# First attention of an eight-core two-layer block: softmax totals from a column of ones in the values, diagonal-only masks, two heads to one VectorE instruction

### What does this kernel compute?

```python
qkv = jnp.einsum('btc,oc->bto', x, w_attn)
q, k, v = jnp.split(qkv, 3, axis=-1)          # then 32 heads of 32
q = _apply_rope(q, cos, sin); k = _apply_rope(k, cos, sin)
scores = jnp.einsum('bhqd,bhkd->bhqk', q, k) / jnp.sqrt(jnp.asarray(hd, x.dtype))
scores = jnp.where(causal, scores, jnp.asarray(-jnp.inf, x.dtype))
attn = jax.nn.softmax(scores, axis=-1)
y = jnp.einsum('bhqk,bhkd->bhqd', attn, v)
aqkv = jnp.einsum('btc,oc->bto', prefix, w_attn)      # prefix: 10 rows
_, ak, av = jnp.split(aqkv, 3, axis=-1)
ascores = jnp.einsum('bhqd,xhkd->bhqk', q, ak) / jnp.sqrt(jnp.asarray(C, x.dtype))
ascores = gating[0] * jax.nn.softmax(ascores.astype(jnp.float32), axis=-1).astype(q.dtype)
y = y + jnp.einsum('bhqk,xhkd->bhqd', ascores, av)
return jnp.einsum('btc,oc->bto', y, w_proj)
```

### What does the change do?

The totals of the softmax no longer come from ScalarE. The values get a 33rd column of ones per head (zeros in the low part), so that the product with the values also gives the total; the prefix values get such columns too, with their operands filled to 128 partitions. The mask is added to the 128 diagonal columns alone, in an instruction of its own over two heads, and one reduction over the two heads takes the maxima of all columns. The low parts of two heads are made by one instruction, in the slot in which the second was made before. The division takes one multiplication for the unit and prefix parts together, and the sum over the prefix probabilities is gone.

```diff
         LIN, SC, OB = m.ps[0:2], m.ps[2:6], m.ps[6:8]
-        Y, YP, YT = (slice(n * P, (n + 1) * P) for n in range(3))
+        pair = lambda u: m.psum[:, 2 + u % 4:4 + u % 4, :]
+
+        HS, HV = HD + 1, HD + 2
+        Y, YP, YT = slice(0, G * HS), slice(G * HS, 2 * G * HS), slice(2 * G * HS, 2 * G * HS + P)
+        both = lambda w: OB[w % 2][:, 0:2 * G * HS].rearrange("p (z g n) -> p z g n", z=2, g=G)
...
         qkT_h, qkT_l = sb("qkT_h", [P, 2, 2, T], F16), sb("qkT_l", [P, 2, 2, T], F16)
-        v_h, v_l = sb("v_h", [P, 3, TT, P], F16), sb("v_l", [P, 3, TT, P], F16)
+        v_h, v_l = sb("v_h", [P, 3, TT, G, HV], F16), sb("v_l", [P, 3, TT, G, HV], F16)
         qk = sb("qk", [P, 2, 2 * P], F32)
...
         cos, sin = sb("cos", [P, TT, 2, HD], F32), sb("sin", [P, TT, 2, HD], F32)
-        bias = sb("bias", [P, T], F32)
+        mask = sb("mask", [P, P], F32)
         bm, gate = sb("bm", [P, G], F32), sb("gate", [P, 1], F32)
+        pm = sb("pm", [P, G], F32)
         akv = sb("akv", [P, 2, NPRE], F32)
...
         akz_h, akz_l = sb("akz_h", [P, 2, GP], F16), sb("akz_l", [P, 2, GP], F16)
-        avz_h, avz_l = sb("avz_h", [GP, 2, P], F16), sb("avz_l", [GP, 2, P], F16)
+        avz_h, avz_l = sb("avz_h", [P, 2, G, HS], F16), sb("avz_l", [P, 2, G, HS], F16)
         RING = 6
...
         probs, probsT = sb("probs", [P, RING, 2 * T], F16), sb("probsT", [P, RING, 2 * T], F16)
-        tot, rc = sb("tot", [P, 2 * TT, 2, G], F32), sb("rc", [P, 2, 2, G], F32)
+        rc = sb("rc", [P, 2, 2, G], F32)
         anm, aprobs = sb("anm", [P, TT * G], F32), sb("aprobs", [P, TT, GP], F32)
-        apT_h, apT_l = sb("apT_h", [GP, 2, TT, P], F16), sb("apT_l", [GP, 2, TT, P], F16)
-        y = sb("y", [P, 2, P], F32)
+        apT_h, apT_l = sb("apT_h", [P, 2, TT, P], F16), sb("apT_l", [P, 2, TT, P], F16)
+        y, yz = sb("y", [P, 2, P], F32), sb("yz", [P, 2, P], F32)
...
         turned = [sem(f"turned{n}") for n in range(RING)]
         at_ready, at_hi, at_lo, ap_done = sem("at_ready"), sem("at_hi"), sem("at_lo"), sem("ap_done")
...
                     n = key_len(u)
-                    sp.wait_ge(exp_lo, u + 1)
+                    sp.wait_ge(exp_lo, u // 2 + 1)
                     wait(sp, av_done, u - RING + 1)
...
                     sp.dma_start(x_at(n), d["xT"][:, t, k, :]).then_inc(xT_in[n], 16)
-                for dst, src in ((m.ident, d["c_ident"]), (bias, d["c_mask"]), (bm, d["c_bm"])):
-                    sp.dma_start(dst[:, :], src).then_inc(const_in, 16)
+                for dst, src in ((m.ident[:, :], d["c_ident"]), (mask[:, :], d["c_mask"]), (bm[:, :], d["c_bm"]), (pm[:, :], d["c_pm"])):
+                    sp.dma_start(dst, src).then_inc(const_in, 16)
                 sp.dma_start(pre[:, :, :], d["preT"]).then_inc(const_in, 16)
...
                         pe.wait_ge(qkt_lo, 2 * (g + 1))
-                    wait(pe, exp_lo, u - 2)
+                    wait(pe, exp_lo, u // 2 - 1)
                     for p in range(3):
...
                         wait(pe, yt_lo, w - 1)
+                    if u == 0:
+                        pe.wait_ge(filled, 6)
                     pe.wait_ge(turned[u % RING], 16 * (u // RING + 1))
...
                         hi, lo = (probsT[:, u % RING, n * P:(n + 1) * P] for n in (c, last + c))
-                        mm = three(OB[w % 2][:, j * HD:(j + 1) * HD], hi, lo,
-                                   v_h[:, g % 3, c, j * HD:(j + 1) * HD], v_l[:, g % 3, c, j * HD:(j + 1) * HD],
+                        mm = three(OB[w % 2][:, j * HS:(j + 1) * HS], hi, lo,
+                                   v_h[:, g % 3, c, j, 0:HS], v_l[:, g % 3, c, j, 0:HS],
                                    c == 0, c == last - 1)
...
                     if n == 1 and k == 0:
-                        pe.wait_ge(exp_lo, UNITS - 2)
+                        pe.wait_ge(exp_lo, UNITS // 2 - 1)
                     pe.wait_ge(yt_lo, TT * k + n + 1)
...
                     pe.wait_ge(at_lo, g + 1)
-                    three(OB[w % 2][:, YP], apT_h[:, g % 2, w % TT, :], apT_l[:, g % 2, w % TT, :], avz_h[:, g % 2, :], avz_l[:, g % 2, :],
-                          True, True).then_inc(ap_done, 1)
+                    if w == 0:
+                        pe.wait_ge(ones_in, 2)
+                    zh, zl = (a[:, g % 2, :, :].rearrange("p g n -> p (g n)") for a in (avz_h, avz_l))
+                    three(OB[w % 2][:, YP], apT_h[:, g % 2, w % TT, :], apT_l[:, g % 2, w % TT, :], zh, zl, True, True).then_inc(ap_done, 1)
...
                         if s == QK_AT[0]:
-                            pe.wait_ge(const_in, 16 * 7)
+                            pe.wait_ge(const_in, 16 * 8)
                         turn_qk(*part)
...
                     act.activation(qk[:, t % 2, :], LIN[t % 2][:, 0:2 * P], ACT.Copy, scale=1 / WS).then_inc(lin_evac, 1)
-                    act.activation(v_h[:, lg % 3, t, :], LIN[t % 2][:, 2 * P:QKV], ACT.Copy, scale=1 / WS).then_inc(lin_evac, 1)
+                    act.activation(v_h[:, lg % 3, t, :, 0:HD], LIN[t % 2][:, 2 * P:QKV].rearrange("p (g n) -> p g n", g=G), ACT.Copy, scale=1 / WS)\
+                        .then_inc(lin_evac, 1)
...
                     if (u := unit(s, EXP)) is not None:
-                        n, w = key_len(u), u // G
-                        act.wait_ge(biased, u + 1)
+                        n = key_len(u)
+                        act.wait_ge(peaked, u // 2 + 1)
                         if u >= RING:
...
                         shift = nmax[:, u % RING:u % RING + 1]
-                        act.activation(probs[:, u % RING, 0:n], SC[u % 4][:, 0:n], ACT.Exp, bias=shift, scale=-1.0).then_inc(exp_hi, 1)
-                        act.activation(SC[u % 4][:, 0:n], SC[u % 4][:, 0:n], ACT.Exp, bias=shift,
-                                       scale=-1.0, accum_out=tot[:, w % (2 * TT), 0, u % G:u % G + 1]).then_inc(exp_done, 1)
+                        act.activation(probs[:, u % RING, 0:n], SC[u % 4][:, 0:n], ACT.Exp, bias=shift).then_inc(exp_hi, 1)
+                        act.activation(SC[u % 4][:, 0:n], SC[u % 4][:, 0:n], ACT.Exp, bias=shift).then_inc(exp_done, 1)
                     for part in finished(s - 1):
...
                         wait(act, ap_done, TT * (g - 1))
-                        act.activation(apT_h[:, g % 2, :, :], LIN[0][0:GP, :].rearrange("p (w n) -> p w n", w=TT), ACT.Copy)\
+                        if g == 0:
+                            act.wait_ge(filled, 6)
+                        act.activation(apT_h[0:GP, g % 2, :, :], LIN[0][0:GP, :].rearrange("p (w n) -> p w n", w=TT), ACT.Copy)\
                             .then_inc(at_hi, 1)
...
-                def biased_scores(u):
-                    n = key_len(u)
-                    dve.wait_ge(s_ready, u + 1)
-                    wait(dve, exp_done, u - RING + 1)
-                    dve.sem_inc(waited, 1)
-                    dve.tensor_tensor_reduce(SC[u % 4][:, 0:n], SC[u % 4][:, 0:n], bias[:, T - n:T], -1.0, BIG,
-                                             ALU.add, ALU.min, nmax[:, u % RING:u % RING + 1]).then_inc(biased, 1)
+                def peaks(u):
+
+                    n, at = key_len(u), slice(u % RING, u % RING + 2)
+                    diagonal = pair(u)[:, :, n - P:n]
+                    dve.wait_ge(s_ready, u + 2)
+                    dve.tensor_tensor(diagonal, diagonal, mask[:, :].unsqueeze(1).broadcast_to([P, 2, P]), ALU.add).then_inc(waited, 1)
+                    dve.wait_ge(waited, u // 2 + 1)
+                    wait(dve, exp_done, u - RING + 2)
+                    dve.tensor_reduce(nmax[:, at], pair(u)[:, :, 0:n], AX.X, ALU.max, negate=True).then_inc(peaked, 1)
+
+                def probs_lo(u):
+
+                    n, at = key_len(u), slice(u % RING, u % RING + 2)
+                    dve.wait_ge(exp_done, u + 2)
+                    split_lo(dve, probs[:, at, n:2 * n], pair(u)[:, :, 0:n], 1.0, probs[:, at, 0:n]).then_inc(exp_lo, 1)
                 def normalise(w):
-                    i, base = w % 2, 3 * w
-                    four = lambda a: a.rearrange("p (g n) -> p g n", g=G)
-                    over = lambda z: rc[:, i, z, :].unsqueeze(2).broadcast_to([P, G, HD])
-                    dve.wait_ge(as_sum, w // TT + 1)
+                    i, base = w % 2, 2 * w
                     dve.wait_ge(av_done, G * (w + 1))
...
                     wait(dve, yt_ready, w - 1)
-                    dve.reciprocal(rc[:, i, :, :], tot[:, w % (2 * TT), :, :]).then_inc(o_step, 1)
+                    dve.reciprocal(rc[:, i, :, :], both(w)[:, :, :, HD]).then_inc(o_step, 1)
                     dve.wait_ge(o_step, base + 1)
-                    dve.tensor_tensor(four(OB[i][:, Y]), four(OB[i][:, Y]), over(0), ALU.mult).then_inc(o_step, 1)
-                    dve.tensor_tensor(four(y[:, i, :]), four(OB[i][:, YP]), over(1), ALU.mult).then_inc(o_step, 1)
-                    dve.wait_ge(o_step, base + 3)
```

(55 more changed lines are left out.)

### What did one profiled run look like?

How to read it: one execution, slowest core, us unless ns; L and a number is a source line. 1 busy time by engine, 2 the same in 40 slices (tenths; PEclk the granted TensorE clock), 3 DMA queues, 4 the chain that set the end, 5 groups by cost and what they waited for, 6 DMA issues and landing times. The chain is left out here.

```text
span 594.0 us, 13157 instructions; the slowest of 8 cores (578.1 to 594.0 us)
## 1 busy us (share of the span) xinstructions
PE 517.2 (87%) x4798; PEld 314.7 (53%) x4798; DVE 442.8 (75%) x1124; ACT 339.7 (57%) x814; POOL 245.0 (41%) x320
## 2 busy tenths in 40 slices
PE   3878789999999999987988999989969896998972
PEld 1443545555555556543544555555856674894430
DVE  2657959898989897968757888786358796775665
ACT  3558769797979797767515321331249893666120
POOL 0473857778787875220000022123337750405200
PEclk9997979999999999997999999999998899789978
DMA  8866999998988967976914160000399903359300
GB/s 207 257 157 133 167 171 150 198 168 178 176 173 170 203 123 150 219 124 126 189 46 151 34 250 1 2 1 0 133 361 255 314 4 132 154 213 212 73 0 35
DMA packets 101552, 86.29 MB, mean 145 GB/s; under 512 B 90096, under 2 KB 91504, under 8 KB 99952
## 3 DMA queue, kind: packets, MB, share of 16 engines
q1 hardware_dynamic: 98832, 72.47, 52.3%
q0 software_dynamic: 2464, 12.85, 8.9%
q10 hardware_dynamic: 192, 0.13, 0.1%
HBM read 66.29 MB, written 0.52 MB: 112 GB/s over the span
## 5 line engine op out<-in xcount | busy, mean ns | idle before, releaser
L318 PE MATMUL bank<-wb_h,xT 128*128 128x384 f16 x512 | 151.3, 341 | 12.5 <-DVE wb_l L76 10.6
L531 ACT ACTIVATE a_probs<-bank,a_nmax 128x128 f16<-128x128 f32 (+3 forms) x128 | 68.5, 535 | 33.6 <-DVE a_nmax L573 27.8
L318 PE MATMUL bank<-wb_l,xT 128*128 128x384 f16 x256 | 87.2, 341 | 0.0
L573 DVE CUSTOM_DVE_ANT_0 bank<-bank,a_bias 128x128 f32<-128x128 f32 (+3 forms) x128 | 60.5, 511 | 23.5 <-PE bank L361 20.0
L318 PEld LDWEIGHTS bank<-wb_h,xT 128*128 128x128 f16 x512 | 51.4, 100 | 48.9 <-DVE wb_l L76 12.7
L532 ACT ACTIVATE bank<-bank,a_nmax 128x128 f32<-128x128 f32 (+3 forms) x128 | 65.4, 511 | 0.0
L76 DVE SCALAR_TENSOR_TENSOR a_probs<-bank,a_probs 128x128 f16<-128x128 f32 (+3 forms) x128 | 61.0, 481 | 0.5 <-ACT bank L532 0.4
L731 POOL TENSOR_TENSOR a_t<-a_qk,a_cos 128x256 f32<-128x256 f32 x32 | 25.5, 798 | 73.7 <-ACT a_qk L487 53.1
L293 PE MATMUL bank<-a_v_h,a_probsT 128*128 128x32 f16 x320 | 38.3, 180 | 9.3 <-DVE yT_l L76 5.2
L293 PEld LDWEIGHTS bank<-a_v_h,a_probsT 128*128 128x128 f16 x320 | 27.4, 97 | 30.5 <-issue 14.7
L816 POOL TENSOR_TENSOR de_rstd<-de_ve,de_half 128x1 f32<-128x1 f32 x12 | 6.6, 549 | 84.2 <-DVE de_ve L797 84.2
(11 more groups left out here) (319 smaller groups left out, 1496.3 us busy)
## 6 DMA issues: line engine op xcount, KB each, us to landing
x<-in_w_attn POOLq DMA_DIRECT2D x24, 384.0 KB, 4.7
s<-in_w_q SPq DMA_DIRECT2D x1, 4096.0 KB, 14.1
l_s<-in_w_xq SPq DMA_DIRECT2D x4, 1024.0 KB, 10.3
l_s<-in_w_o SPq DMA_DIRECT2D x1, 4096.0 KB, 20.9
s<-in_w_xk SPq DMA_DIRECT2D x1, 4096.0 KB, 25.8
l_s<-in_ctxT SPq DMA_DIRECT2D x1, 4096.0 KB, 13.4
x<-in_w_attn SPq DMA_DIRECT2D x8, 384.0 KB, 8.7
l_s<-in_ctx_rows SPq DMA_DIRECT2D x1, 3072.0 KB, 9.8
```

What stands on the lines that cost most here:

```text
L318: mm = pe.matmul(LIN[i % 2][:, 0:QKV], m.xT[:, i, k, int(p == 2), :], (w_l if p == 1 else w_h)[:, lg % 2, k, :], start=(n == 0), stop=(n = ...
L531: act.activation(probs[:, u % RING, 0:n], SC[u % 4][:, 0:n], ACT.Exp, bias=shift, scale=-1.0).then_inc(exp_hi, 1)
L573: dve.tensor_tensor_reduce(SC[u % 4][:, 0:n], SC[u % 4][:, 0:n], bias[:, T - n:T], -1.0, BIG, ALU.add, ALU.min, nmax[:, u % RING:u % RING ...
```

### How fast was the old version?

| | |
|---|---|
| time, median of 3 runs | 597.91 us (596.41 to 598.52) |
| profiled execution, slowest core | 594.0 us span (cores 578.1 to 594.0) |
| TensorE busy | 517.2 us (87%) |
| VectorE busy | 442.8 us (75%), 1124 instructions |
| ScalarE busy | 339.7 us (57%), 814 instructions |
| GpSimd busy | 245.0 us (41%) |
| granted TensorE clock, mean of the span | 0.953 |

### What was expected?

TensorE was taken to set the pace, with VectorE's work and the score-bank loop deciding. Stalls of 3 to 4 us plus 2 us in the last round, less 2 to 3 us given back, led to 600.5 us, range 594 to 607.

### Did it help?

Slower: a run takes 1.3% more time than it did.

The kernel got slower: 603.41 us, median of 4 runs (602.38 to 606.23), beside 597.16 us before, now a median of 4 runs (590.6 to 598.52); the ratio is 1.0133, 95% interval 1.0086 to 1.018. The prediction was 600.5 us, range 594 to 607. The profiled execution had a span of 600.6 us on its slowest core (cores 589.0 to 600.6).

What follows compares the result with a forecast made beforehand.

Steps and rivals of the forecast that it cites:

- VectorE's work per pair of heads: VectorE, pair of 512 keys: mask and maximum about 1.7 us instead of 1.35 us; 5 to 10 us more work over 64 pairs.
- wait for the score banks: Longer bank loop stalls TensorE 0.2 to 0.3 us at long tiles, hidden at short ones; 3 to 4 us in eight rounds.
- joint low part: VectorE: one low-part instruction over 1,024 columns takes 1.2 us and gives back about 0.1 us.
- The last round: Last attention round, without projections to hide behind: 2 us more.
- What the change gives back: Earlier ends of the exponentials and of the division give back 2 to 3 us.
- ScalarE's relief: ScalarE loses 128 accumulator reads of 221 ns, 28 us busy, mostly off the path; worth little by itself.

### Why was the prediction right in its direction and small in its terms?

The main cause of the slowdown is VectorE's order and grain of work in the steady rounds: each pair of heads takes longer there and in longer pieces, and TensorE waits for what stands behind. The two-head instructions made a round 2.4 us longer (28.9 us with the column of ones alone, 31.3 us with all of the change), while the column of ones with its 128-row prefix operands made it 1.0 us shorter (from 29.9 us). The difference of 1.4 us a round is what the change cost: 10.3 us at the end of the attention stage (295.0 to 305.3 us, mean of the cores), 6 to 8 us in the time of the slowest core (603.41 us beside 597.16 us, ratio 1.0133), as the rest of the kernel, which the change does not touch, came out some 3 us shorter in the profiled run than in that of before. A "round" is the work on one group of four heads, and there are eight; "steady" ones are the fourth to sixth.

- **VectorE's work per pair of heads.** The prediction held that a separate mask and a joint maximum take 1.7 us for two heads of 512 keys, where two fused instructions took 1.35 us, and that VectorE gains 5 to 10 us of work in all. Measured: 1.70 us and 8.8 us. This step was right. The mask of 128 columns over two heads costs 427 ns, and the reduction still reads every column and takes 1.22 of the former 1.35 us, so masking fewer columns saved next to nothing: the fused instruction had masked them in the pass that takes the maximum. With the mask instruction alone taken out of the changed kernel, the steady round fell from 31.3 to 29.8 us.
- **Where TensorE waits.** The prediction had TensorE wait for the score banks, 0.2 to 0.3 us at each long tile, 3 to 4 us in all. This is the term that was mis-sized: the two-head instructions together cost 2.4 us in each steady round and 15.1 us at the stage end. Set matmul by matmul beside the kernel with the column of ones alone, the starts are later by 0.3 us a round at the scores, where TensorE waits for the banks. Most of the rest lies at waits for short results that are queued behind the long instructions: 0.5 us for the low halves of the prefix probabilities, 0.4 us for those of the turned outputs, 0.2 us before the transposition of the prefix values (the profile names no semaphore there), and 0.6 us for the low part of queries and keys, told next. The first of these sit in VectorE's program order behind 1.7 us of mask and maximum or 1.22 us of joint low part.
- **A collision that the prediction did not have.** The 0.6 us are lost at one matmul of the round, the first of the projection behind the last prefix product. It waits for the low part of queries and keys, which stands on VectorE behind the sum of outputs and prefix part. With the division as changed, that sum reads SBUF alone, and it took 0.83 us instead of 0.29 us in 16 of the 24 steady rounds of the eight cores, beside an instruction of GpSimd that issues a transfer. TensorE's step from matmul to matmul was there 0.17 us less than the sum's length in each of the 24 rounds, 0.66 us where the sum was long. With mask and maximum by the head again, 16 of the 24 rounds had it too, and 8 with the mask instruction taken out; with the low parts by the head, and with the column of ones alone, none had, and the step was 0.06 us. On core 0 after:

```profile
155.80 1.15 POOL L739 DMA_DIRECT2D x<-in_w_attn  x2
156.38 0.84 DVE L607 TENSOR_TENSOR a_y<-a_yz 128x128 f32<-128x128 f32 x1
157.15 0.68 DVE L76 SCALAR_TENSOR_TENSOR a_qkT_l<-bank,a_qkT_h 128x512 f16<-128x512 f32 x1
157.88 0.34 PE L324 MATMUL bank<-wb_h,xT 128*128 128x384 f16 x1 [0.45 <-DVE a_qkT_l L76]
```

So up to 0.5 of the 2.4 us a round come from where VectorE's later program happens to meet GpSimd's, and not from the added length alone; a kernel with the two-head instructions but the sum read from PSUM was not tried.
- **Two causes, not one.** With the low parts by the head again, the round was 30.6 us; with mask and maximum by the head again, 30.2 us; with both, 28.9 us. The longer mask and maximum are the larger of the two in the steady rounds (1.8 us if added alone, against 1.3 us). In the first two rounds together it is the joint low part that costs: by medians of the cores they took 68.2 us after, 64.8 us with the low parts by the head again, 68.4 us with mask and maximum by the head again and 64.5 us with both. What holds those rounds wasn't tried.
- **The last round.** The prediction had the last round, which has no projections to hide behind, lose 2 us more. From its first to its last scores it took 30.4 us before and 30.6 us after (sums of the median intervals), so the change as a whole left it as it was. Taken apart, the step was right: with the column of ones alone it took 28.5 us, so the two-head instructions cost it 2.0 us, and the rest of the change gave that back. With mask and maximum alone put back by the head it took 28.5 us too, so the cost is theirs.
- **What the change gives back.** The prediction counted 2 to 3 us from earlier ends on ScalarE and VectorE and thought nothing of the prefix product's rows. Measured, the column of ones alone took the kernel to 586.28 us (ratio 0.984, 0.9735 to 0.9945), and in the steady rounds its main part is on TensorE: with the same kernel reading the prefix product from 40 partitions the round was 29.7 us instead of 28.9, and the kernel before with only that product filled to 128 partitions had 29.1 instead of 29.9 us and took 588.89 us. The relief of the other engines is the remaining 0.2 us of a steady round. In the whole time the shares are not settled: the kernel with the column that reads the prefix product from 40 partitions was still 1.0% faster than before (ratio 0.9904, 0.9868 to 0.9939), most of it in the first two rounds, and the filled product alone 1.2% (0.9883, 0.9818 to 0.9949). The sum came out on the right side and near in size by luck: a cost (2.4 us a round) and a gain (1.0 us a round) were both taken too small, and the rest of the kernel, which had no term, ran some 3 us shorter in the profiled run.
- **ScalarE's relief** of 28 us of reads was called worth little. In the steady rounds that holds, by the 0.2 us above. Only 11.3 us of busy time went, since the reads lay largely under the next instruction.

The Trainium skill, "VectorE: DVE Perf Modes", in the section on the TRN2 errata, says that SBUF's latency shows between instructions, so one large tile pays it once and many small ones pay it each, and advises tiles of 512 elements or more. The trace agrees on the direction (in the kernel with the column of ones alone, 139.83 to 140.42): a low part of 512 columns takes 0.68 us and lets the next instruction start after 0.59 us, so that two in a row would take 1.27 us, and the joint one takes 1.22 us. So 0.05 us is saved, where the prediction had put 0.1 us, and it was lost many times over in the waits behind it.

### What carries over to other kernels?

Joining instructions of an in-order engine saves its small fixed cost once and makes every short result behind it late by the whole added length; before joining, list which other engines wait for what stands behind, and keep those ahead of the long piece. A mask or scale that rides in an instruction which passes over all columns anyway is cheaper than a shorter instruction of its own. When a change bundles a gain with a loss, take it apart: here half of it was worth 1.6%, and 0.8 of its 1.0 us in a steady round came from an edit, the zero-filled operands, that stood in the change only as a by-product. When an instruction is changed from a PSUM operand to SBUF alone, look at its longest times and not only at its median: here the median stayed at 0.29 us, and the long ones held TensorE.

### What did the runs show of the hardware?

Changing between matmuls of 128 rows and of 40 rows cost TensorE time. Between neighbours of 128 rows and a product of 40 rows the starts were 0.11 us apart going in and 0.23 us going out, against 0.03 and 0.05 us when the product was filled with zeros to 128 rows (0.23 us is the widest such gap; 0.15 us was the common one); four such products in a round made 0.8 us of 29.9. The Trainium skill, "TensorEngine Tiling (Array Packing)", section Key Properties, has the rule: changing the tiling mode, and not just the tile, drains TensorE. The gaps agree with it, if a product of 40 rows counts as another mode than one of 128, which the rows do not say by themselves.

The sum of outputs and prefix part used to read one operand from a PSUM bank and took 286 to 289 ns each time. With both operands in SBUF (the changed division) its 32 instances took 291 ns at the least and up to 1,320 ns. The first line is of before, the second of after (core 0, duration min/median/max):

```profile
L589 DVE TENSOR_TENSOR a_y<-a_y,bank x32: 286/289/289, 63.9 to 298.7; 128x128 f32<-128x128 f32 x32
```

```profile
L607 DVE TENSOR_TENSOR a_y<-a_yz x32: 291/292/1320, 57.9 to 301.5; 128x128 f32<-128x128 f32 x32
```

Over all eight cores, 65 of the 256 sums after took over 310 ns, and each of the 65 ran beside a GpSimd instruction; before, 90 of the 256 did so too and none took over 290 ns. Where a GpSimd instruction with two operands in SBUF (`wb_l<-x,wb_h`) was under way at the start, the sum ended 0.15 us after that one's end, however long it had to wait (17 cases, sums of 0.34 to 1.74 us). The Trainium skill, "SBUF — State Buffer", section SBUF: two separate sides, states that a VectorE instruction with two SBUF inputs and a GpSimd one that reads SBUF take a shared pair of ports as an exclusive lock, the later one waiting in full. These durations agree. A GpSimd instruction that issues a transfer held the sum up as well: in the 36 cases that began beside one, the sum took 0.59 to 0.86 us. What this costs the kernel as a whole wasn't tried by itself; in the steady rounds it reached TensorE at the matmul described above.
